# A two-layer decoder on one core: the first layer's gated experts as products of rounded halves, and a ranking by the eight largest

## The chip, the cores and the metric

The kernel runs on one core of one Trainium2 chip. The metric is the device time of one execution in microseconds. The core has five engines with a queue of instructions each: TensorE (PE, matrix products and transposes, its weight loads shown as PEld), VectorE (DVE), ScalarE (ACT), GpSimd (POOL) and SyncE (SP, which here only issues DMA). They wait for one another through semaphores.

## The reference

Four sequences of 512 tokens with 128 features run through two layers, each of self attention, cross attention over 77 context tokens, and experts. The part that changes is the first layer's expert block, in fp32:

```python
scores = x @ w_gate                                   # 8 experts
topk_scores, topk_idx = jax.lax.top_k(scores, 2)
topk_probs = jax.nn.softmax(topk_scores, axis=-1)
gating = sum(one_hot(topk_idx, 8) * topk_probs[..., None], axis=-2)
hidden = silu(einsum('bsd,edm->ebsm', x, w_g)) * einsum('bsd,edm->ebsm', x, w_u)   # m = 176
y = einsum('bse,ebsd->bsd', gating, einsum('ebsm,emd->ebsd', hidden, w_d))
x = x + y                                             # x on the right: the layer norm of x
```

The second layer's experts (16, of which 4 count, hidden width 512, gelu) are ranked in the same way, with distances to keys in the logits.

## The kernel before

The four sequences are done in two rounds of two slots. A round has stages A (self attention), B (cross attention), C (the 8 experts), D (the second layer's quantised self attention), E (its cross attention, no loop of its own) and F (the 16 experts). Each stage is a loop of steps, written out for every engine: in a step an engine does its share of the software pipeline (the product of step i, the evacuation of step i-1 and so on) and then the pieces that a table (`PIECES`, filled by `_place(stage, step, ...)`) puts at that step. A piece is a small job that belongs to a neighbouring stage or to the other slot: the transposes of the normalised input (`T`), gate logits (`gate`), the ranking (`rank0` to `rank2`), the softmax over the chosen (`gate2`), the transposes of the gates (`gateT`), the transposes and the addition of the output (`Y`), the projections of stage D (`Q`, `K`, `V`). The order of each engine is what is written; nothing is scheduled at run time but the waits.

Stage C treats the 8 x 176 = 1408 hidden units as 11 tiles of 128, for both slots: 22 steps. In a step TensorE makes the gate product (L856) and the up product (L860), both 128 x 128 times 128 x 512 in fp32, spreads the gates over the hidden units with a bf16 product (L861), and adds the down product of two steps before into one bank (L869). ScalarE takes the silu of the gate product (L1109) and at the end of a slot copies the sum (L1113). VectorE multiplies silu by the up product (L1466) and, for the step before, by the spread gates (L1473). GpSimd has nothing in C but the normalisation for stage D. Each fp32 product is two instructions of TensorE (two passes).

Stage F has 128 steps. Its operands are split into two halves: a rounded one in fp32r, made by ScalarE for the weights (L1120) and by GpSimd for the hidden values (L1688), and the difference, made by VectorE (L1394, L1527). A product is then three products of halves (L924 to L926 up, L936 to L938 down).

The ranking compares each logit with each other one in arrays of 8 x 8 or 16 x 16 per token: equal, times "comes earlier", greater, their sum, and the sum over the others (L1347, L1350, L1352, L1355, L1357). In stages D and F its three parts stand at steps of their own.

SP loads all weights of stage C at the start. In stage B GpSimd multiplies each pair's probabilities by a mask (L1642), once in each of 16 pairs; the exponential of ScalarE releases it.

## Time and profile before

| | |
|---|---|
| median of 3 runs | 1434.62 us (1429.91 to 1441.93) |
| profiled execution | 1438.01 us, span 1436.3 us |
| granted TensorE clock, mean | 0.959 |
| PE busy | 1250.1 us, 87% |
| PEld busy | 766.7 us, 53% |
| DVE busy | 984.5 us, 69% |
| ACT busy | 790.2 us, 55% |
| POOL busy | 619.7 us, 43% |

The share of an engine over the whole span is an average over stages with different bounds. The rows are therefore read by stage: round one has stage A up to about 160 us, B to 270, C to 339, D to 502, F to about 705, and round two repeats it. In rows in order of time the first number is the start and the second the duration in microseconds; in square brackets stand the idle time of the engine in front of the instruction and who ended it. Successive matmuls overlap in the rows: the distance from start to start is what one costs. The clock column is a share of 2.4 GHz; 0.5 is 1.2 GHz.

### The profile page before, as it was taken

The numbers are of one execution on the slowest core, as the hardware profiler recorded it, in microseconds if no ns is written. First come the engines' busy times: TensorE is split into PE (matmuls) and PEld (weight loads), VectorE is DVE, ScalarE is ACT, GpSimd is POOL, SyncE is SP. The second block draws the span as 40 slices with busy tenths as digits, with TensorE's granted clock in tenths as the row PEclk, the third lists the DMA queues.
The fourth block names the chain that finished last, engine by engine and source line by source line (L and its number), as shares of the span: only waits on it lengthen the run. The fifth ranks groups of instructions, "written<-read, shape, count | busy, mean of one in ns | idle before, by whom it ended". The sixth has DMA issues, their size and how long they took to land.

```text
span 1436.3 us, 22195 instructions
## 1 busy us (share of the span) xinstructions
PE 1250.1 (87%) x6737; PEld 766.7 (53%) x6827; DVE 984.5 (69%) x2559; ACT 790.2 (55%) x1565; POOL 619.7 (43%) x1007
## 2 busy tenths in 40 slices
PE   8999999997776687999888989999977676889997
PEld 3344566543444365777633445665434343657775
DVE  6666544466886668888766765435568866688887
ACT  1555344335986655666525643444268776556664
POOL 4224201104887544555622232011158875445553
PEclk9899999999999899999989999999999987999999
DMA  7000000000000021111100000000000000111111
GB/s 263 1 1 1 1 1 1 1 0 1 2 2 2 16 59 44 45 45 45 47 30 1 2 1 1 1 1 1 0 1 1 2 1 23 52 44 45 45 51 38
DMA packets 18152, 32.93 MB, mean 23 GB/s; under 512 B 1726, under 2 KB 6386, under 8 KB 17906
## 3 DMA queue, kind: packets, MB, share of 16 engines
q1 hardware_dynamic: 18034, 31.51, 7.1%
q8 instruction: 56, 0.92, 0.3%
q14 instruction: 62, 0.51, 0.1%
HBM read 30.45 MB, written 1.05 MB: 22 GB/s over the span
## 4 chain that ended last, share of the span: by engine, by line
PE 60%; POOL 12%; DVE 12%; issue 10%; ACT 4%; DMA 0%; POOLq 0%; DVEq 0%; SPq 0%; ACTq 0%
POOL shared_acf L1654 7%; PE low_banks L809 4%; PE low_banks L936 3%; PE low_banks L938 3%; PE low_banks L937 3%; PE bank L783 3%; PE low_banks L860 2%; PE bank L869 2%; PE low_banks L924 2%; PE bank L770 2%; PE low_banks L856 2%; PE low_banks L926 2%; PE low_banks L925 2%; PE bank L629 2%; PE low_banks L796 2%
## 5 line engine op out<-in xcount | busy, mean ns | idle before, releaser
L1654 POOL TENSOR_SCALAR shared_acf<-shared_acf,drin 128x512 bf16<-128x512 f32 x256 | 184.3, 720 | 55.9 <-DVE drin L1501 35.2
L1134 ACT ACTIVATE shared_acf<-shared_bd 128x512 f32<-128x512 int8 x256 | 160.0, 626 | 60.5 <-POOL shared_acf L1654 56.5
L892 PE MATMUL low_banks<-cb,shared_acf 128*128 128x128 bf16 x1024 | 108.0, 234 | 78.7 <-POOL shared_acf L1654 43.0
L1688 POOL TENSOR_SCALAR hidden_r<-hid_extra 128x512 fp32r<-128x512 f32 x128 | 112.2, 876 | 98.5 <-ACT hid_extra L1148 57.0
L892 PEld LDWEIGHTS low_banks<-cb,shared_acf 128*128 128x128 bf16 x1024 | 75.5, 104 | 144.1 <-POOL shared_acf L1654 83.4
L1423 DVE CUSTOM_DVE_ANT_0 low_banks<-low_banks,cb 128x128 f32<-128x128 f32 (+3 forms) x256 | 118.8, 517 | 24.4 <-PE low_banks L730 24.2
L1688 POOL TENSOR_SCALAR hidden_r<-shared_bd 128x512 fp32r<-128x512 f32 x128 | 95.0, 743 | 91.6 <-ACT shared_bd L1148 84.6
L936 PE MATMUL low_banks<-hidden_r,weights_r 128*128 128x512 f32 x256 | 104.9, 410 | 32.0 <-DVE hidden_r L1527 16.1
L1493 DVE COPY shared_bd<-low_banks 128x512 bf16<-128x512 bf16 x256 | 105.4, 414 | 29.8 <-PE low_banks L892 27.8
L1527 DVE TENSOR_TENSOR hidden_r<-hid_extra,hidden_r 128x512 fp32r<-128x512 f32 x128 | 97.4, 771 | 36.0 <-POOL hidden_r L1688 35.9
L1527 DVE TENSOR_TENSOR hidden_r<-shared_bd,hidden_r 128x512 fp32r<-128x512 f32 x128 | 89.5, 699 | 22.7 <-POOL hidden_r L1688 22.6
L938 PE MATMUL low_banks<-hidden_r,weights_r 128*128 128x512 f32 x256 | 101.1, 395 | 0.0
L937 PE MATMUL low_banks<-hidden_r,weights_r 128*128 128x512 f32 x256 | 100.9, 394 | 0.0
L1148 ACT ACTIVATE shared_bd<-low_banks,small 128x512 f32<-128x512 f32 x86 | 59.3, 689 | 71.0 <-PE low_banks L926 70.7
L1642 POOL TENSOR_TENSOR shared_bd<-shared_bd,cf 128x256 f32<-128x256 f32 x32 | 20.4, 637 | 178.8 <-ACT shared_bd L1094 178.6
L1087 ACT ACTIVATE shared_bd<-low_banks 128x1024 f32<-128x1024 f32 x32 | 32.8, 1026 | 95.8 <-PE low_banks L809 95.8
L1076 ACT ACTIVATE shared_acf<-bank 128x512 f32<-128x512 f32 x132 | 64.6, 525 | 32.4 <-PE bank L718 31.8
L1148 ACT ACTIVATE hid_extra<-low_banks,small 128x512 f32<-128x512 f32 x86 | 59.3, 689 | 38.5 <-PE low_banks L926 38.4
L1630 POOL TENSOR_SCALAR_AFFINE_SELECT shared_acf<-shared_acf 128x256 f32<-128x256 f32 x88 | 34.7, 407 | 105.2 <-ACT shared_acf L1076 104.6
L924 PE MATMUL low_banks<-hidden_r,weights_r 128*128 128x512 f32 x172 | 77.6, 451 | 1.6 <-DVE X L1286 1.6
L936 PEld LDWEIGHTS low_banks<-hidden_r,weights_r 128*128 128x128 f32 x256 | 48.6, 190 | 55.6 <-DVE weights_r L1394 21.3
L906 PE MATMUL bank<-shared_bd,masked_v 128*128 128x512 bf16 x240 | 71.3, 417 | 2.9 <-DVE shared_bd L1493 1.3
(267 smaller groups left out, 3257.4 us busy)
## 6 DMA issues: line engine op xcount, KB each, us to landing
w1F<-in_f_w SPq DMA_DIRECT2D x40, 256.0 KB, 2.7
w2F<-in_f_w SPq DMA_DIRECT2D x40, 256.0 KB, 2.7
X<-in_x SPq DMA_DIRECT2D x4, 256.0 KB, 3.5
wBk<-in_b_wk SPq DMA_DIRECT2D x1, 1024.0 KB, 9.7
out<-shared_acf SPq DMA_DIRECT2D x4, 256.0 KB, 3.4
cf<-in_const_f SPq DMA_DIRECT2D x1, 968.0 KB, 13.0
cb<-in_const_b SPq DMA_DIRECT2D x1, 864.0 KB, 14.6
small<-in_w_small SPq DMA_DIRECT2D x1, 709.0 KB
```

Of the source, the lines that this page charges most:

```text
L892: last = tr(bf_bank(2 + j % 2)[:, k * P:k * P + P], Pb[:, j % 4, k * P:k * P + P], ident_b)
L924: mm(score[i % 3][:], wh, xTh[:, s, :], start=True, stop=False)
L936: mm(bank[2 + g % 2][:], wh, hh[:, j % 3, :], start=(f == 0), stop=False)
L937: mm(bank[2 + g % 2][:], wh, hl[:, j % 3, :], start=False, stop=False)
L938: mm(bank[2 + g % 2][:], wl, hh[:, j % 3, :], start=False, stop=(f == FT1 - 1)).then_inc(rs["f_dn"], 1)
L1134: av(Ed[:, j % 4, :], y8[:, j % 4, :], ACT.Exp, scale=1.0 / GRID, accum_out=dsum[:, j % 4:j % 4 + 1]).then_inc(rs["d_exp"], 1)
L1148: av(hid1[i % 4], score[i % 3][:], ACT.Gelu, bias=b1F[:, e * FT1 + f:e * FT1 + f + 1]) \
L1423: ins = v.tensor_tensor_reduce(both[:, h, :], both[:, h, :], causal_b[:, S - (r + 1) * P:S], -1.0, -NEG, ALU.add, ALU.min, dst[:, h:h + 1])
L1493: v.tensor_copy(PTd[:, n % 2, :, qt * P:qt * P + P], bf_bank(2 + j % 2)[:, 0:S].rearrange("p (t q) -> p t q", t=T)) \
L1527: v.tensor_tensor(hl[:, j % 3, :], hid1[j % 4], hh[:, j % 3, :], ALU.subtract) \
L1654: g.tensor_scalar(Pb[:, j % 4, :], Ed[:, j % 4, :], drin[:, j % 4:j % 4 + 1], 8.0, ALU.mult, ALU.add).then_inc(rs["d_p4"], 1)
L1688: g.tensor_scalar(hh[:, i % 3, :], hid1[i % 4], 1.0, 1.0, ALU.mult, ALU.mult).then_inc(rs["f_hi"], 1)
```

## The change

The first layer's expert weights become fp32r tensors that hold the rounded half. The fp32 weights are loaded in each round into memory that stage A has just left (behind a wait of SP for the last attention product), and GpSimd splits them in six parts during stage B: in round one a rounding copy and a subtraction, in round two the subtraction alone. The input is split too (ScalarE one more copy, VectorE one subtraction), and so are the hidden values: ScalarE rounds (`hh`), GpSimd subtracts (`hl`). Each of the three fp32 products of a step becomes three products of halves. The down product now comes three steps behind, the hidden values have four buffers, and VectorE makes both of its products in one step. VectorE serves the pieces of a step in the following step. Pieces of stage C move to other steps, so that each stands alone.

The ranking becomes: the eight largest logits per token, all but the first K of them overwritten with a huge value, and the K largest found in the logits and replaced by -1e30; `gate2` then keeps what was replaced. Its three parts become one piece, and `gate2` and `gateT` move forward in D and F. The table for "comes earlier" is gone. As the new weight memory covers the value tables of stage A, GpSimd sets their ones and zeros again in stage F.

```diff
+for _i, *_p in ((3, 1, "T"), (4, 1, "gate"), (5, 1, "rank"), (7, 1, "gate2"), (10, 1, "gateT"), (14, 0, "Y")):
+    _place("C", _i, "C", *_p)
+for _i, _p in ((17, "xq"), (19, "T"), (20, "Q"), (22, "K"), (24, "V")):
+    _place("C", _i, "D", 0, _p)
+_place("C", 22 + C_LAG + 2, "C", 1, "Y")
...
                 for rnd in range(ROUNDS):
                     rs = rounds[rnd]
+                    sp.wait_ge(rs["a_pv"], SLOTS * NG)
+                    for dst, src in ((raw0[:, 0:EM], c_g), (raw1[:, 0:EM], c_u), (raw0[:, EM:EM + LOWD], c_d[:, 0:LOWD]),
+                                     (raw1[:, EM:EM + DM - LOWD], c_d[:, LOWD:DM])):
+                        sp.dma_start(dst, src).then_inc(ld_C, 16)
...
-                            mm(bank[i % 2][:], wCg[:, m * P:m * P + P], xnT[:, s, :], start=True,
-                               stop=True).then_inc(rs["c_g"], 1)
+                            at = slice(m * P, m * P + P)
+                            mm(bank[i % 2][:], wCg[:, at], xTh[:, s, :], start=True, stop=False)
+                            mm(bank[i % 2][:], wCg[:, at], xTl[:, s, :], start=False, stop=False)
+                            mm(bank[i % 2][:], wCg_l[:, at], xTh[:, s, :], start=False, stop=True).then_inc(rs["c_g"], 1)
...
-                        j = i - 2
+                        j = i - C_LAG
                         if 0 <= j < SLOTS * MT0:
                             s, m = j // MT0, j % MT0
-                            pe.wait_ge(rs["c_hid"], j + 1)
+                            pe.wait_ge(rs["c_lo"], j + 1)
                             if j == MT0:
                                 pe.wait_ge(rs["c_yc"], 1)
-                            mm(bank[6][:], wCd[:, m, :], hid0[:, j % 3, :], start=(m == 0),
+                            wh = wCd[:, m * D:m * D + D]
+                            mm(bank[6][:], wh, hh[:, j % 3, :], start=(m == 0), stop=False)
+                            mm(bank[6][:], wh, hl[:, j % 3, :], start=False, stop=False)
+                            mm(bank[6][:], wCd_l(m), hh[:, j % 3, :], start=False,
                                stop=(m == MT0 - 1)).then_inc(rs["c_y"], 1)
...
-                                if stage == "F":
+                                if stage in "CF":
                                     av(xTh[:, s, :], b7[:], ACT.Copy)
                                 av(xnT[:, s, :], b7[:], ACT.Copy).then_inc(free, 1)
...
+                        j = i - 1
+                        if 0 <= j < SLOTS * MT0:
+                            act.wait_ge(rs["c_hid"], j + 1)
+                            if j >= 3:
+                                act.wait_ge(rs["c_y"], j - 2)
+                            av(hh[:, j % 3, :], hid0[:, j % 4, :], ACT.Copy).then_inc(rs["c_hi"], 1)
...
+                            for t in range(T):
+                                last = v.max(top8[:, t, :], L[:, t, :])
+                            last.then_inc(rs["rank_step"], 1)
+                            dve.wait_ge(rs["rank_step"], 3 * q + 1)
+                            v.memset(top8[:, :, K:8], -NEG).then_inc(rs["rank_step"], 1)
+                            dve.wait_ge(rs["rank_step"], 3 * q + 2)
+                            for t in range(T):
+                                last = v.match_replace(rest[:, t, :], top8[:, t, :], L[:, t, :], NEG)
+                            last.then_inc(rs["rank_step"], 1)
...
+                        if 0 <= j - 4 < len(c_parts):
+                            hi, raw, lo = c_parts[j - 4]
+                            if j == 4:
+                                pool.wait_ge(ld_C, 64 * (rnd + 1))
+                            if rnd == 0:
+                                chain(g.tensor_scalar(hi, raw, 1.0, 1.0, ALU.mult, ALU.mult))
+                            g.tensor_tensor(lo, raw, hi, ALU.subtract).then_inc(rs["c_w"], 1)
...
-                    norm("D", 0)
+                    for j in range(SLOTS * MT0):
+                        for part in {15: (0,), 16: (1, 2), 17: (3, 4)}.get(j, ()):
+                            norm("D", 0, part)
+                        pool.wait_ge(rs["c_hi"], j + 1)
+                        if j >= 3:
+                            pool.wait_ge(rs["c_y"], j - 2)
+                        g.tensor_tensor(hl[:, j % 3, :], hid0[:, j % 4, :], hh[:, j % 3, :], ALU.subtract) \
+                            .then_inc(rs["c_lo"], 1)
...
+                        if i in VS_AT and rnd + 1 < ROUNDS:
+                            values = Vs[VS_AT.index(i)]
+                            g.memset(values[:, :, :, DK + 1:VC], 0.0)
+                            g.memset(values[:, :, :, DK:DK + 1], 1.0)
```

TensorE, one step in the middle of stage C, before (each fp32 row is two passes on the chip):

```order
L861 MATMUL bank<-GT,cb 128x512
L869 MATMUL bank<-shared_acf,wCd 128x512
L856 MATMUL low_banks<-xnT,wCg 128x512
L860 MATMUL low_banks<-xnT,wCu 128x512
L861 MATMUL bank<-GT,cb 128x512
```

and the same step of the change (`hidden_r` holds the halves `hh`, `hl` and the rounded input, `xTl` the rest of the input):

```order
L873 MATMUL bank<-GT,cb 128x512
L882 MATMUL bank<-hidden_r,wCd 128x512
L883 MATMUL bank<-hidden_r,wCd 128x512
L884 MATMUL bank<-hidden_r,weights_low 128x512
L865 MATMUL low_banks<-hidden_r,wCg 128x512
L866 MATMUL low_banks<-xTl,wCg 128x512
L867 MATMUL low_banks<-hidden_r,weights_low 128x512
L870 MATMUL low_banks<-hidden_r,wCu 128x512
L871 MATMUL low_banks<-xTl,wCu 128x512
L872 MATMUL low_banks<-hidden_r,weights_r 128x512
L873 MATMUL bank<-GT,cb 128x512
```

Between two spread products stand nine products instead of three.

VectorE in stage F, the ranking of slot 1 among the halves of hidden values (L1527) and of weights (L1394), before:

```order
L1335 TENSOR_REDUCE gmax<-Lg 128x4
L1527 TENSOR_TENSOR hidden_r<-hid_extra,hidden_r 128x512
L1345 TENSOR_TENSOR gsub<-Lg,gmax 128x64
L1347 TENSOR_TENSOR cmp<-Lg 128x1024
L1527 TENSOR_TENSOR hidden_r<-hid_extra,hidden_r 128x512
L1394 TENSOR_TENSOR weights_r<-w1F,weights_r 128x512
L1350 TENSOR_TENSOR cmp<-cmp,cf 128x1024
L1352 TENSOR_TENSOR cmp<-Lg 128x1024
L1527 TENSOR_TENSOR hidden_r<-shared_bd,hidden_r 128x512
L1394 TENSOR_TENSOR weights_r<-w2F,weights_r 128x512
L1540 SCALAR_TENSOR_TENSOR shared_acf<-low_banks,small,shared_bd 128x512
L1355 TENSOR_TENSOR cmp<-cmp 128x1024
```

and in the change (L1540 and L1408 are now the halves, L1553 the sum of an expert):

```order
L1355 TENSOR_REDUCE gmax<-Lg 128x4
L1540 TENSOR_TENSOR hidden_r<-hid_extra,hidden_r 128x512
L1361 TENSOR_TENSOR gsub<-Lg,gmax 128x64
L1364 MAX top<-Lg 128x8 x4
L1367 MEMSET top 128x4x4
L1370 MATCH_REPLACE gtop<-top,Lg 128x16 x4
L1540 TENSOR_TENSOR hidden_r<-hid_extra,hidden_r 128x512
L1408 TENSOR_TENSOR weights_r<-w1F,weights_r 128x512
L1540 TENSOR_TENSOR hidden_r<-shared_bd,hidden_r 128x512
L1408 TENSOR_TENSOR weights_r<-w2F,weights_r 128x512
L1553 SCALAR_TENSOR_TENSOR shared_acf<-low_banks,small,shared_bd 128x512
```

The five passes over 1024 elements that stood in three steps are nine small instructions in one.

## Rows read from the trace of the kernel before

**Rows 1.** Windows: length, then busy time of each engine, clock, DMA.

```profile
core 0: us, PE busy (x) PEld busy (x) DVE busy (x) ACT busy (x) POOL busy (x), PEclk, DMA share, GB/s
...
270.70:332.30 61.60, 60.59 (x170) 26.89 (x174) 34.42 (x79) 18.91 (x30) 8.07 (x18) 1.00 0.00 1
...
339.10:500.00 160.90, 114.50 (x824) 64.80 (x838) 123.56 (x399) 123.81 (x337) 123.13 (x182) 0.92 0.02 5
...
548.00:560.00 12.00, 7.36 (x26) 4.76 (x25) 11.93 (x19) 6.99 (x10) 4.09 (x5) 0.91 0.16 45
...
620.00:700.00 80.00, 78.98 (x339) 61.83 (x345) 68.89 (x104) 52.00 (x85) 45.44 (x54) 1.00 0.20 58
```

**Rows 2.** Timeline, one step of stage C (start us, duration us).

```profile
277.25 0.38 PE L861 MATMUL bank<-GT,cb 128*128 128x512 bf16 x1
...
277.46 1.02 PE L869 MATMUL bank<-shared_acf,wCd 128*128 128x512 f32 x2
277.72 0.69 DVE L1466 TENSOR_TENSOR shared_acf<-shared_acf,low_banks 128x512 f32<-128x512 f32 x1 [1.49 <-PE bank L861]
...
278.32 1.02 PE L856 MATMUL low_banks<-xnT,wCg 128*128 128x512 f32 x2
...
278.32 0.68 DVE L1473 TENSOR_TENSOR shared_acf<-shared_acf,bank 128x512 f32<-128x512 f32 x1
...
279.18 1.02 PE L860 MATMUL low_banks<-xnT,wCu 128*128 128x512 f32 x2
...
280.04 0.38 PE L861 MATMUL bank<-GT,cb 128*128 128x512 bf16 x1
```

**Rows 3.** Timeline, two products of halves in stage F.

```profile
518.98 0.39 PE L924 MATMUL low_banks<-hidden_r,weights_r 128*128 128x512 f32 x1
...
519.20 0.39 PE L925 MATMUL low_banks<-xTl,weights_r 128*128 128x512 f32 x1
```

**Rows 4.** Timeline, first and last gate product and end of stage C, round one.

```profile
270.70 1.12 PE L856 MATMUL low_banks<-xnT,wCg 128*128 128x512 f32 x2 [0.85 <-DVE X L1455]
...
332.27 1.08 PE L856 MATMUL low_banks<-xnT,wCg 128*128 128x512 f32 x2
...
334.63 0.69 DVE L1466 TENSOR_TENSOR shared_acf<-shared_acf,low_banks 128x512 f32<-128x512 f32 x1 [1.10 <-PE bank L861]
...
337.99 0.60 ACT L1113 ACTIVATE shared_acf<-bank 128x512 f32<-128x512 f32 x1 [4.01 <-PE bank L869]
338.64 0.66 PE L690 MATMUL bank<-cf,shared_acf 128*128 128x128 f32 x4 [0.69 <-ACT shared_acf L1113]
```

**Rows 5.** GpSimd by line (ns min/median/max), and its fifth mask product of stage B.

```profile
L1642 POOL TENSOR_TENSOR shared_bd<-shared_bd,cf x32: 635/637/641, 166.6 to 974.6; 128x256 f32<-128x256 f32 x32
...
L1688 POOL TENSOR_SCALAR hidden_r<-hid_extra x128: 611/895/1648, 509.6 to 1426.5; 128x512 fp32r<-128x512 f32 x128
...
187.74 0.64 POOL L1642 TENSOR_TENSOR shared_bd<-shared_bd,cf 128x256 f32<-128x256 f32 x1 [5.85 <-ACT shared_bd L1094]
```

**Rows 6.** End of stage A's last attention product; a DMA group with its landing time.

```profile
157.65 0.60 ACT L1068 ACTIVATE shared_bd<-bank 128x512 f32<-128x512 f32 x1 [4.51 <-PE bank L770]
...
w1F<-in_f_w SPq DMA_DIRECT2D x40, 256.0 KB, 2.7
```

**Rows 7.** Timeline, VectorE's ranking in stage F and TensorE behind it.

```profile
548.05 0.65 DVE L1331 SCALAR_TENSOR_TENSOR Lg<-bank,x,cstF 128x16 f32<-128x16 f32 x4
...
550.02 1.21 DVE L1347 TENSOR_TENSOR cmp<-Lg 128x1024 bf16<-128x1024 f32 x1
...
557.55 0.47 PE L936 MATMUL low_banks<-hidden_r,weights_r 128*128 128x512 f32 x1 [3.59 <-DVE shared_acf L1540]
558.03 1.22 DVE L1357 TENSOR_REDUCE masked_v<-cmp 128x64 f32<-128x1024 bf16 x1
```

**Rows 8.** Timeline, TensorE: stage B's gate logits; stage D in the ranking.

```profile
251.09 1.03 PE L683 MATMUL bank<-small,xnT 128*128 128x8 f32 x8 [0.78 <-ACT xnT L1001]
...
479.21 0.44 PE L892 MATMUL low_banks<-cb,shared_acf 128*128 128x128 bf16 x4 [2.38 <-POOL shared_acf L1654]
```

144 lines of the change are left out of this document (62 added, 82 removed).

## The prediction

> **What bounds the kernel now.** I read the windows by stage first, then the order of time inside the stage that is changed, then its two ends, then the places outside it that the change touches. All figures are of one profiled execution, 1438.01 us, 3.4 us above the median of the runs (1434.62).
>
> The windows [rows 1] show stage C (the first layer's gated experts) of the first round with TensorE busy 60.59 of 61.60 us at a granted clock of 1.00, VectorE at 34.4, ScalarE at 18.9, GpSimd at 8.1. TensorE is the bound here and nothing else comes near. The order of time [rows 2] shows why: a step begins with the spread product (0.21 us to the next start), then the down product, the gate product and the up product, each of them one fp32 product in two passes and each 0.86 us to the next start (278.32 to 279.18, for one). From 277.25 to 280.04 is **2.79 us a step** (3 x 0.86 + 0.21). VectorE's two products start 0.47 us behind the spread product and take 0.69 and 0.68, and are long done.
>
> Stage F already does what the change brings to C: a product as three products of rounded halves. There one starts every 0.23 us [rows 3], and a window of 80 us holds 339 of them (0.236 each) at clock 1.00 [rows 1]. So three cost **0.69 us where the fp32 product costs 0.86**.
>
> The ends of stage C in round one [rows 4]: first gate product 270.70, last one 332.27, last VectorE product pair from 334.63, copy of the sum 337.99, transposes 338.64, and with these stage D begins. That is 61.6 + 6.4 = **67.9 us**, twice in the kernel, 9.5% of it.
>
> **The change, part by part.**
>
> *Products in C.* A step becomes nine rounded products and the spread: 10 x 0.228 = 2.28 us, 0.51 less. From the first gate product to the last there are 21 steps. Before: 21 x 2.79 = 58.6, less two downs not yet there (1.7), is 56.9; the remaining 4.7 of the measured 61.6 is served pieces (about 2.8 of TensorE work: transposes, gate logits, the next stage's projections) and about 1.9 of waiting. After: 21 x 2.28 = 47.9, less three downs not yet there (2.05), plus 2.4 of pieces (two projections now fall behind the last gate product) is 48.2, plus the same 1.9 of waiting: 50.2. Waits may grow, since ScalarE, VectorE and GpSimd get more work in a shorter step. VectorE: 1.37 of 2.28. ScalarE: silu and the new rounding copy, 2 x 0.60 (the copy in [rows 4] is of that size) = 1.20. GpSimd: one subtraction of 512 columns; the nearest row is its product of 256 columns, 0.635 to 0.641 us [rows 5], so 1.27 by doubling. All fit. From the spread product's start a half is ready after 0.47 + 0.69 + 0.68 + about 0.7 + about 1.35 = 3.9 us and is used 6.8 us later (three steps), so about 2.9 us of lateness is absorbed; the densest pieces (two table loads and an exponential on ScalarE, the gate arithmetic on VectorE, GpSimd's normalisation in front of three subtractions) come to 2 to 3. I take 0 more, with 0 to 3 per round for the range.
>
> *Tail of C.* From the last gate product: 1.37 to the spread, 0.47 + 1.37 on VectorE, 0.65 rounding, 1.4 subtraction, 0.9 down products; then a piece placed in front of the copy (a projection 0.2 + latency 0.2, ScalarE copy 0.6), 0.65 for the copy of the sum: 7.8 to 8.0 us, against 6.4. Sum of C: 50.2 + 8.0 = 58.2 against 67.9, **-9.7 a round**.
>
> *Transposed input.* ScalarE makes the rounded copy first and the full copy second. In front of the gate logits of slot 0 TensorE already waits 0.78 us for that copy [rows 8], at the end of stage B where it is the bound: **+0.6 a round**. In slot 1 the logits now stand a step later, so nothing there.
>
> *Weights.* Four loads (2112 KB) now wait for the last attention product of stage A, each round, in front of the expert loads in SP's queue, whose first is wanted only late in stage D. That product is done at 157.65; GpSimd comes to the wait after its fourth mask product, 181.9, and is idle until 187.74 [rows 5, 6]. One 256 KB load lands in 2.7 us [rows 6], 95 KB a microsecond; even at that rate, one after another, all are there in 22.3 us, at 180. Cost nothing, by a margin of 2 us before the wait and 5 more before anyone needs GpSimd. The splitting: a rounding copy of 704 columns (about 0.9) and a subtraction (1.75 at the rate of the 256-column row) is 2.7 us in front of each of six mask products, in an idle stretch of 5.85 [rows 5]. Nothing, with 3 us of cover left; without it each would cost 2.7. VectorE's ones and zeros for the value tables are set again by GpSimd in stage F, two short fills: 0 to 2, I take 1 once.
>
> *Ranking.* Sixteen experts: five VectorE passes over 1024 elements, in stage F 1.21 us the first and 1.22 the last, 5.94 together [rows 7]. In place of them nine small instructions. Their cost is in no row. The nearest, four operations on 16 columns, take 0.65 together [rows 7]: 0.16 each, 1.5 for nine. Bounds 1.3 and, if each took the 0.65, 5.9. I take 1.5, as operand sizes are the same; VectorE saves 4.4 us in each place. The Trainium skill (VectorE: DVE Perf Modes, section Two Vector instructions with no wait between them) has a value load and a match-replace as two instructions; by it there are 13, 2.1 us, and the sum below would be smaller by about 2. In stage F VectorE is busy 11.93 of 12 us around the ranking and TensorE 7.36 [rows 1], and TensorE stands 3.6 us there [rows 7]: nearly all of it comes back, **-4.0 a round** (0 to 5.5, since the clock was 0.91 in that window against 1.00 later). In stage D TensorE stands 2.38 us in one place of the ranking [rows 8], but GpSimd and ScalarE are as full as VectorE (123 to 124 of 160.9 us each, [rows 1]): **-2.5 a round** (0 to 4.4). Eight experts: 2.0 of 256-element passes against 1.5, nothing.
>
> *Sum.* A round: -9.7 + 0.6 - 4.0 - 2.5 = -15.6; two: -31.2; with the fills -30.2. 1438.0 - 30.2 = 1407.8 against this execution, 1404.4 against the median. I say **1405 us**, -2.1%.
>
> **Rivals.**
>
> *A. C's waits eat part, and the ranking was hidden.* The late pieces cost 3 us a round more, and what VectorE no longer does in D and F was covered by GpSimd or by waits on weights. For it: D's three engines are equally full, and the order of pieces on VectorE is one step behind. Against it: the saturated window in F. Price: 2 x 3 + 2 x 4.5 = 15; time 1420, with anything from 1413 on.
>
> *B. GpSimd's subtraction becomes C's bound; slower than before.* In stage F GpSimd's rounding of 512 columns takes 0.61 at best and 1.65 at worst [rows 5], 2.7 times as long, while VectorE subtracts. If that stretch held for the new subtraction it would take 2.7 x 1.27 = 3.4 us a step. It decides from 2.28 us on, and from 2.28 + 30/44 = 2.96 us the whole kernel gains nothing. At 3.4: 44 x 1.12 = 49, 1454 us. Against it: GpSimd's mask products in stage B stay within 0.635 and 0.641 over 32 instances while VectorE works on PSUM, and VectorE's two products in C each read one operand from PSUM [rows 2]. The Trainium skill (SBUF — State Buffer, section SBUF: two separate sides) gives a port lock between the two engines, for VectorE operations with both inputs in SBUF or in a two-port mode; the rows agree, and by it only the once-per-slot subtraction of the input and some pieces would hold GpSimd.
>
> *C. The weights land late.* Were the four loads as slow as at the start of the kernel or worse, each microsecond beyond 187.7 would be one of stage B, per round. At 35 us from issue: 2 x 5 = 10, 1415 us. Against it: no other traffic then.
>
> *D. The rounded products don't run at stage F's pace in C,* since each is preceded by a wait or a clock that falls in a hole (F's window of 12 us shows 0.91). Halfway, 2.5 us a step: +10, 1415 us.
>
> **Chances.** Forecast 0.64 (own range 1393 to 1413), A 0.20, B 0.05, C 0.04, D 0.07. Range: low end, the forecast with no waiting in C (4 less) and the ranking at its full bounds (2 x 3.4), and the spread of the runs shown (some 5 below their median): 1390. High end, A with its full price and a little: 1423. About 2 in 10 lie outside. Changes of 1% (14 us) can be told from none: faster than 1420.3 has 0.84, within 1% 0.10, slower 0.06.
>
> **What would show it.** In the new profile: step from spread product to spread product in C 2.28 us at clock 1.00; stage C from first gate product to the transposes 58 us a round; GpSimd's subtraction near 1.3 us, and no stall of TensorE on it; GpSimd's splitting in B with no later mask product; the nine ranking instructions near 1.5 us and no stand of 3.6 us in F after them. I am wrong if GpSimd's subtraction is over 2.28 us, if TensorE stands in C for the halves, if B grows by more than 1 us a round, or if D and F keep their lengths.

## The result, and the profile after

The changed kernel takes **1429.95 us** (median of 20 runs, 1424.73 to 1435.95) where the kernel before takes 1437.46 (20 runs, 1429.88 to 1446.12): ratio 0.9942, 95% interval 0.9921 to 0.9962. That is 0.6% faster, some 8 us, where 30 were forecast. The prediction of 1405 us and its range from 1390 are wrong: 1429.95 lies above the range's end of 1423.

A stage's length is read here from its first product to the first one of the next stage (C ends with stage D's first score product; F with its own last down product, 7.5 us ahead of the next round's first product), in us, from one profile each:

| | A | B | C | D | F |
|---|---|---|---|---|---|
| before, round 1 / 2 | 141.6 / 143.1 | 111.9 / 111.9 | 68.4 / 68.4 | 163.5 / 163.8 | 217.6 / 213.8 |
| changed, round 1 / 2 | 141.6 / 147.1 | 112.2 / 114.3 | 69.6 / 65.3 | 162.3 / 162.8 | 214.6 / 209.9 |

C, from which 19.4 of the forecast's 30 us were to come, gives 2.0. The windows of stage C in the changed kernel, both rounds, and stretches of ten microseconds within it (columns as in [rows 1]: stretch, length, then PE, PEld, DVE, ACT, POOL busy, and the granted clock):

```profile
269.50:339.10 69.60, 61.82 (x250) 44.19 (x256) 42.61 (x92) 32.88 (x56) 36.54 (x40) 0.89 0.00 1
290.00:300.00 10.00, 7.03 (x28) 4.99 (x28) 6.94 (x15) 4.39 (x9) 3.85 (x3) 0.84 0.00 0
310.00:320.00 10.00, 10.00 (x45) 7.38 (x45) 7.50 (x19) 4.58 (x8) 6.28 (x10) 1.00 0.00 1
320.00:330.00 10.00, 7.36 (x25) 4.79 (x24) 6.07 (x7) 2.83 (x5) 5.71 (x6) 0.70 0.00 0
984.90:1050.20 65.30, 57.51 (x250) 41.19 (x256) 42.65 (x92) 32.88 (x56) 36.57 (x40) 0.97 0.00 1
```

The kernel before, the same stage in round one:

```profile
270.70:339.10 68.40, 66.02 (x184) 29.09 (x189) 37.28 (x83) 20.71 (x33) 8.07 (x18) 1.00 0.00 1
```

TensorE's work has shrunk as forecast, but it now stands 7.8 us in each round (69.60 - 61.82, 65.30 - 57.51) where it stood 2.4, and in the stretches in which it stands the granted clock is below 1.00. Between them all is as it should be. TensorE's products of one step, in order of time (start, duration; the step is from L865 to L865):

```profile
305.18 0.39 PE L865 MATMUL low_banks<-hidden_r,wCg 128*128 128x512 f32 x1
305.41 0.39 PE L866 MATMUL low_banks<-xTl,wCg 128*128 128x512 f32 x1
...
307.03 0.40 PE L883 MATMUL bank<-hidden_r,wCd 128*128 128x512 f32 x1
307.26 0.39 PE L884 MATMUL bank<-hidden_r,weights_r 128*128 128x512 f32 x1
307.49 0.40 PE L865 MATMUL low_banks<-hidden_r,wCg 128*128 128x512 f32 x1
```

307.49 - 305.18 is **2.31 us a step** at clock 1.00, 2.28 forecast, 2.79 in [rows 2]. The loss is at two places. The first is the second slot's gates, before that slot's first gate product (step 11 of 22):

```profile
292.69 1.29 POOL L1671 TENSOR_TENSOR hidden_r<-shared_bd,hidden_r 128x512 fp32r<-128x512 f32 x1 [0.30 <-ACT hidden_r L1134]
292.69 0.18 DVE L1380 RECIPROCAL gsum<-gsum 128x4 f32<-128x4 f32 x1
292.90 1.12 DVE L1381 TENSOR_TENSOR gres<-gexp,gsum 128x32 f32<-128x32 f32 x1
...
294.27 0.19 DVE L1388 TENSOR_TENSOR gres<-gres,Gs 128x32 f32<-128x32 f32 x1
...
295.18 0.40 PE L692 MATMUL bank<-cb,Gs 128*128 128x128 bf16 x4 [0.73 <-DVE Gs L1385]
...
296.60 0.63 ACT L1134 ACTIVATE hidden_r<-shared_bd 128x512 fp32r<-128x512 f32 x1 [3.13 <-DVE shared_bd L1485]
297.13 0.58 ACT L1066 ACTIVATE GT<-bank 128x512 bf16<-128x512 bf16 x1
...
297.82 0.76 PE L865 MATMUL low_banks<-hidden_r,wCg 128*128 128x512 f32 x1 [2.24 <-issue]
...
302.67 0.63 PE L866 MATMUL low_banks<-xTl,wCg 128*128 128x512 f32 x1
303.10 0.62 PE L867 MATMUL low_banks<-hidden_r,weights_low 128*128 128x512 f32 x1
```

VectorE's multiplication of 32 columns takes 1.12 us; its sister at 294.27, with two inputs as well, takes 0.19. It ends at 294.02, 0.04 after GpSimd's subtraction, which had started 0.21 us ahead of it. TensorE stands 0.73 us for the gates and then 2.24 for their transposed copy, which on ScalarE stands behind a rounding that waits for VectorE (the row says "issue" and names no engine; e5 below shows the wait). After it the products are 0.43 us apart (302.67 to 303.10), a clock of half, until 303.5.

The second place is stage D's quantised input, which VectorE makes in the last third of C:

```profile
321.78 2.66 POOL L1671 TENSOR_TENSOR hidden_r<-shared_bd,hidden_r 128x512 fp32r<-128x512 f32 x2
321.85 1.48 DVE L1295 TENSOR_SCALAR shared_bd<-xn 128x512 int8<-128x512 f32 x1 [1.36 <-POOL xn L1610]
323.36 1.37 DVE L1296 CAST shared_bd<-shared_bd 128x512 bf16<-128x512 int8 x1
...
324.78 0.61 PE L629 MATMUL bank<-cb,shared_bd 128*128 128x128 bf16 x4 [2.65 <-DVE shared_bd L1296]
```

VectorE first waits 1.36 us for the normalised input, which GpSimd makes between its subtractions, and then both of its instructions take over a microsecond beside two subtractions (below, without these, 0.42 and 0.43). TensorE stands 2.65 us. In the tail of C it stands 0.95 us for the last subtractions and 1.18 us for the copy of the sum (the same 1.18 in e2 below):

```profile
335.77 0.51 PE L882 MATMUL bank<-hidden_r,wCd 128*128 128x512 f32 x1 [0.95 <-POOL hidden_r L1671]
```

Outside C, GpSimd's splitting of the weights, and the ranking and the gate logits of stage B:

```profile
179.61 0.64 POOL L1662 TENSOR_TENSOR shared_bd<-shared_bd,cf 128x256 f32<-128x256 f32 x1 [4.09 <-ACT shared_bd L1109]
180.22 0.78 POOL L1658 TENSOR_SCALAR wCg<-masked_v 128x704 fp32r<-128x704 f32 x1
181.08 1.68 POOL L1659 TENSOR_TENSOR weights_low<-masked_v,wCg 128x704 fp32r<-128x704 f32 x1
186.09 0.64 POOL L1662 TENSOR_TENSOR shared_bd<-shared_bd,cf 128x256 f32<-128x256 f32 x1 [3.33 <-ACT shared_bd L1109]
...
249.84 1.06 PE L689 MATMUL bank<-small,xnT 128*128 128x8 f32 x8 [1.18 <-ACT xnT L1016]
...
257.35 0.36 DVE L1364 MAX8 top<-Lg 128x8 f32<-128x8 f32 x4
257.79 0.08 DVE L1367 MEMSET top<- 128x24 f32 x1
257.90 0.09 DVE L1370 MATCH_VALUE_LOAD gtop<-top,Lg 128x8 f32 x1
257.98 0.15 DVE L1370 MATCH_REPLACE8 gtop<-top,Lg 128x8 f32<-128x8 f32 x1
```

The weights are there, and GpSimd is idle again for 3.33 us before the next mask product. The logits wait 1.18 us, 0.78 in [rows 8]. Stage B is 0.4 us longer in round one and 2.4 in round two: the same 0.4, another 0.4 in front of C's first gate product (1.22 us for VectorE's sum instead of 0.85), and 1.6 us of slower products behind the logits, where the granted clock is 0.89 over 15 us. The other runs have this fall in some executions and not in others (B of round two is 112.6 us without it). A ranking runs from 257.35 to 258.54.

### The profile page after: what moved, and what is told of

It is laid out like the page before. It is cut to its first block, busy times and chain, and to the rows that moved or that the text cites. A ratio compares the mean times of both kernels' runs of the same rounds, so it can differ in the third digit from the quotient of the medians.

```text
span 1430.0 us, 22721 instructions
## 1 busy us (share of the span) xinstructions
PE 1233.9 (86%) x6867; PEld 792.5 (55%) x6959; DVE 985.3 (69%) x2629; ACT 814.4 (57%) x1611; POOL 702.8 (49%) x1073
## 4 chain that ended last, share of the span: by engine, by line
PE 59%; POOL 13%; DVE 12%; issue 11%; ACT 5%; another core or an unknown queue 0%; POOLq 0%; DVEq 0%; ACTq 0%
POOL shared_acf L1681 6%; PE low_banks L815 4%; PE low_banks L951 4%; PE low_banks L953 3%; PE low_banks L952 3%; PE bank L789 3%; PE low_banks L939 2%; PE bank L776 2%; PE low_banks L941 2%; PE low_banks L940 2%; PE bank L635 2%; POOL xn L1610 2%; PE low_banks L736 2%; PE bank L837 2%; PE low_banks L802 2%
## 5 line engine op out<-in xcount | busy, mean ns | idle before, releaser
L1681 POOL TENSOR_SCALAR shared_acf<-shared_acf,drin 128x512 bf16<-128x512 f32 x256 | 178.6, 698 | 58.4 <-DVE drin L1514 37.6
L1719 POOL TENSOR_SCALAR hidden_r<-shared_bd 128x512 fp32r<-128x512 f32 x128 | 99.0, 774 | 89.6 <-ACT shared_bd L1169 84.4
L1540 DVE TENSOR_TENSOR hidden_r<-hid_extra,hidden_r 128x512 fp32r<-128x512 f32 x128 | 96.4, 765 | 34.6 <-POOL hidden_r L1719 34.6
L1540 DVE TENSOR_TENSOR hidden_r<-shared_bd,hidden_r 128x512 fp32r<-128x512 f32 x128 | 89.4, 699 | 24.5 <-POOL hidden_r L1719 24.3
L1169 ACT ACTIVATE shared_bd<-low_banks,small 128x512 f32<-128x512 f32 x86 | 59.3, 690 | 67.2 <-PE low_banks L941 66.9
L1102 ACT ACTIVATE shared_bd<-low_banks 128x1024 f32<-128x1024 f32 x32 | 32.8, 1024 | 96.9 <-PE low_banks L815 96.9
L1671 POOL TENSOR_TENSOR hidden_r<-shared_bd,hidden_r 128x512 fp32r<-128x512 f32 x44 | 56.8, 1297 | 50.7 <-ACT hidden_r L1134 50.6
```

Of the source, the lines that this page charges most:

```text
L1169: av(hid1[i % 4], score[i % 3][:], ACT.Gelu, bias=b1F[:, e * FT1 + f:e * FT1 + f + 1]) \
L1540: v.tensor_tensor(hl[:, j % 3, :], hid1[j % 4], hh[:, j % 3, :], ALU.subtract) \
L1681: g.tensor_scalar(Pb[:, j % 4, :], Ed[:, j % 4, :], drin[:, j % 4:j % 4 + 1], 8.0, ALU.mult, ALU.add).then_inc(rs["d_p4"], 1)
L1719: g.tensor_scalar(hh[:, i % 3, :], hid1[i % 4], 1.0, 1.0, ALU.mult, ALU.mult).then_inc(rs["f_hi"], 1)
```

## The experiments

Ratios are to runs of the kernel before on the same chip, in square brackets the 95% interval. Stage lengths are given for round 1 / round 2.

**Theory one:** in C, GpSimd's subtraction (1.29 us in each step of 2.31) holds a port that certain VectorE instructions need, and delays the normalisation in the same queue; both make VectorE late at two places, where TensorE then stands, and the clock falls behind the stands. **Rivals:** the chain through ScalarE (two table loads of 1.28 us) is what is late; the clock falls by itself; the ranking gives nothing.

**e1_rank_only.** The kernel before, the ranking alone:

```diff
-for _k in range(3):
-    _place("C", 5, "C", 1, f"rank{_k}")
+_place("C", 5, "C", 1, "rank")
...
+                            for t in range(T):
+                                last = v.match_replace(rest[:, t, :], top8[:, t, :], L[:, t, :], NEG)
```

> The kernel before with the new ranking alone (and its pieces' places in stages D and F); stage C keeps its fp32 products. If the ranking gives what the stages of the changed kernel show (D 1.3 and 1.0 us shorter, F 3.0 and 3.9), this kernel is 9 us below the kernel before, 1428 us, and the products of rounded halves are worth nothing or cost a little; D and F have the lengths of the changed kernel (162.5 and 212 us). Rival: the gain in D and F came from elsewhere (where the clock fell), then it stays within 2 us of the kernel before.

Measured: 0.9922 [0.9895, 0.9949], 11 us (7 to 15 by the interval). C 68.1 / 68.1, D 160.6 / 161.3, F 213.0 / 210.3; A of round two 152.0. By the times the ranking alone gives as much as the whole change: the products of rounded halves, as built, are worth nothing that these runs can tell.

**e2_narrow.** GpSimd's subtraction on 8 columns instead of 512; the low half of the hidden values is left out, the high half goes into the product in its place:

```diff
-                        g.tensor_tensor(hl[:, j % 3, :], hid0[:, j % 4, :], hh[:, j % 3, :], ALU.subtract) \
+                        g.tensor_tensor(hl[:, j % 3, 0:8], hid0[:, j % 4, 0:8], hh[:, j % 3, 0:8], ALU.subtract) \
-                            mm(bank[6][:], wh, hl[:, j % 3, :], start=False, stop=False)
+                            mm(bank[6][:], wh, hh[:, j % 3, :], start=False, stop=False)
```

> The changed kernel with GpSimd's subtraction cut from 512 columns to 8; the low half of the hidden values is left out, the down product takes the high half twice, so TensorE's work is unchanged. Theory one (GpSimd's 1.30 us instructions hold the port that VectorE's small instructions and its two passes of the quantised input want, and put off the normalisation): VectorE's instruction of 1.12 us goes back to 0.2, the two of 1.48 and 1.37 to 0.42, TensorE stands less than 1 us at each of the two places, stage C is 60 us or less a round instead of 69.6 and 65.3, and the kernel is 10 to 18 us below the changed one. Rival (the table loads of ScalarE and the length of the chain hold TensorE, the port is a side matter): C shortens by less than 3 us a round. Rival (the clock falls in C of itself): no stall and yet a granted clock under 1.00, gain under 5 us.

Measured: 0.9817 [0.9772, 0.9862]. C 58.4 / 58.4; to the transposes, where the forecast's 58.2 ends, it is 57.9. The windows of stage C, and VectorE's groups within it in round one (idle before in the last column):

```profile
272.80:331.10 58.30, 55.14 (x254) 40.10 (x255) 38.75 (x92) 32.87 (x56) 12.56 (x40) 1.00 0.00 1
974.50:1032.80 58.30, 55.14 (x254) 40.09 (x255) 38.76 (x92) 32.87 (x56) 12.55 (x40) 1.00 0.00 1
```

```profile
L1296 DVE CAST shared_bd<-shared_bd 128x512 bf16<-128x512 int8 x1 | 0.4, 427 | 0.0
L1295 DVE TENSOR_SCALAR shared_bd<-xn 128x512 int8<-128x512 f32 x1 | 0.4, 420 | 0.0
L1381 DVE TENSOR_TENSOR gres<-gexp,gsum 128x32 f32<-128x32 f32 x1 | 0.2, 191 | 0.0
```

The three held instructions take 0.43, 0.42 and 0.19 us, clock 1.00 all through. One stand of 1.80 us before the second slot's first gate product stays:

```profile
299.80 0.47 PE L865 MATMUL low_banks<-hidden_r,wCg 128*128 128x512 f32 x1 [1.80 <-issue]
```

At the last down products TensorE waits 0.18 us for GpSimd where the changed kernel waits 0.95. So in the changed kernel's order GpSimd's subtraction costs C 5 to 11 us a round (69.6 and 65.3 against 58.4 here, 66.9 and 63.7 in e11), by the port, by its own length and by the clock together; e2 does not part them. ScalarE's table loads are still there, so they do not make what went. They do lie ahead of the 1.80 us that stay: behind the second load VectorE waits 2.00 us for silu, just before the gates.

**e3_halves.** The subtraction in two instructions:

```diff
+                        for c in (slice(0, S // 2), slice(S // 2, S)):
+                            last = g.tensor_tensor(hl[:, j % 3, c], hid0[:, j % 4, c], hh[:, j % 3, c], ALU.subtract)
+                        last.then_inc(rs["c_lo"], 1)
```

> The changed kernel with GpSimd's subtraction made in two instructions of 256 columns. Theory one, with a lock that lasts as long as one instruction: VectorE's held instructions wait for one of 0.64 instead of 1.29 us: 1.12 becomes 0.8 at most, 1.48 and 1.37 become 1.1 at most; each of the two stands of TensorE shrinks by about 1 us, 2 to 6 us for the kernel. Rival (the lock is taken again at once by the second instruction, since both stand ready in GpSimd's queue): the same durations of 1.1 to 1.5, and a time within 2 us of the changed kernel, or slower by the second instruction's start, 0.1 us a step off the path.

Measured: 0.9937 [0.9912, 0.9963], as the changed kernel; C 67.5 / 66.4. The timeline at the second slot's gates and at the quantised input:

```profile
295.16 1.44 POOL L1672 TENSOR_TENSOR hidden_r<-shared_bd,hidden_r 128x256 fp32r<-128x256 f32 x2 [0.15 <-ACT hidden_r L1134]
295.52 0.43 DVE L1381 TENSOR_TENSOR gres<-gexp,gsum 128x32 f32<-128x32 f32 x1
295.99 0.65 DVE L1385 CAST Gs<-gres 128x32 bf16<-128x32 f32 x1
```

```profile
324.48 2.76 POOL L1672 TENSOR_TENSOR hidden_r<-shared_bd,hidden_r 128x256 fp32r<-128x256 f32 x4
324.55 2.98 DVE L1295 TENSOR_SCALAR shared_bd<-xn 128x512 int8<-128x512 f32 x1 [1.62 <-POOL xn L1610]
327.56 0.43 DVE L1296 CAST shared_bd<-shared_bd 128x512 bf16<-128x512 int8 x1
```

The rival's time holds; its durations hold at neither place. At the gates the product of 32 columns is held 0.43 us instead of 1.12, as it gets in between the two halves, but then the cast behind it is held by the second half (0.65 us, 0.18 alone), and the stand of TensorE goes from 0.73 to 0.65 only. At the quantised input four subtractions of 0.72 us stood ready in GpSimd's queue, and VectorE's instruction got in after the last of them, 2.98 us; the stand of TensorE there grew from 2.65 to 3.35 us. In the changed kernel the same instruction, with two subtractions of 512 columns ready, had got in after the first (1.48 us), and the second took 1.44 us instead of 1.26. So shorter instructions gave nothing here; how many of GpSimd's instructions one of VectorE's has to wait for, these runs leave open.

**e4_xq_later.** Stage D's input quantised where GpSimd's queue has gaps:

```diff
-for _i, _p in ((17, "xq"), (19, "T"), (20, "Q"), (22, "K"), (24, "V")):
+for _i, _p in ((19, "xq"), (21, "T"), (22, "Q"), (24, "K"), (26, "V")):
...
-                        for part in {15: (0,), 16: (1, 2), 17: (3, 4)}.get(j, ()):
+                        for part in {16: (0,), 17: (1, 2), 18: (3, 4)}.get(j, ()):
```

> The changed kernel with stage D's input quantised two steps later (19 instead of 17, and what follows it moved by two steps) and GpSimd's normalisation for it one step later, so that it waits for nothing when GpSimd comes to it. Theory one: the wait of 1.36 us of VectorE for the normalised input goes, the two held instructions stay long, and the stand of 2.65 us of TensorE at the second place shrinks to 1 or less; the tail grows by up to 1; 2 to 5 us less for the kernel, more where the clock then stays at 1.00 (stage C of round one 65 instead of 69.6). Rival (lock alone makes the stand, the wait was covered): the stand stays above 2 us, time within 2 us of the changed kernel.

Measured: 0.9865 [0.9817, 0.9913], C 63.8 / 62.7. The stand of 2.65 is gone, and so is the hold that was expected to stay: the instructions take 0.47 and 0.43 us, as they fall into a gap between two subtractions. From the last gate product to stage D it takes 9.1 us, with two stands of 0.69 and 0.91 us for the last projections. The stands of 0.73 and 2.23 us for the gates are as before.

**e5_late_wait.** From here to e8 each kernel has the edits of the one above. TensorE waits for the transposed gates where they are read:

```diff
                             if m == 0:
                                 pe.wait_ge(rs["f_xl"], s + 1)
-                                pe.wait_ge(rs["piece_free"], NTH["C", s, "gateT"] + 1)
...
+                            if m == 0:
+                                pe.wait_ge(rs["piece_free"], NTH["C", s, "gateT"] + 1)
                             mm(bank[4 + i % 2][:], spread0[:, m * P:m * P + P], GT[:, s, :], start=True,
```

> The kernel of e4_xq_later, and in it TensorE waits for the second slot's transposed gates just ahead of the spread product that reads them, no longer ahead of that slot's first gate product. In e4 TensorE stands 0.73 us for the gates and then 2.23 until the transposed copy is made. Six products (1.38 us) can now run in the second stand. If that wait is what makes it: stand 0.9 instead of 2.23, C shorter by 1.3 us a round and by a little more where the clock fell behind it, 3 to 5 us for the kernel. Rival (TensorE waits there for silu's or VectorE's results, late as they are, and not for the gates): the stand only moves to the next product, gain under 1 us a round.

Measured: 0.9848 [0.9816, 0.9881], C 60.0 / 59.9. The stand is not 0.9 but two of 0.28 and 0.18 us, and C is 3.8 and 2.8 us shorter than in e4, about twice what the stand was worth: behind it the clock falls less (0.95 over stage C of round one in e4, 0.98 here). By the times e4 and e5 can't be told apart.

**e6_early_gates.** Ranking, gates and transposes of the second slot a step earlier:

```diff
-for _i, *_p in ((3, 1, "T"), (4, 1, "gate"), (5, 1, "rank"), (7, 1, "gate2"), (10, 1, "gateT"), (14, 0, "Y")):
+for _i, *_p in ((3, 1, "T"), (4, 1, "gate"), (4, 1, "rank"), (6, 1, "gate2"), (9, 1, "gateT"), (14, 0, "Y")):
```

> The kernel of e5_late_wait, and in it the second slot's ranking stands in step 4 instead of 5, its normalised gates in 6 instead of 7 and their transposes in 9 instead of 10. Theory one (the port held by GpSimd's subtraction makes the gates late, once, and the change had put their transposes in the step just ahead of their use): both stands at that place go, the held instruction stays long but now costs nothing, clock 1.00 through the stage, C 60 us or less a round before the tail's share, 59 to 61 in all; 3 to 6 us below e5. Rival (ScalarE's two table loads and VectorE's burst of 2 us make the chain late wherever they stand): a stand of 1 us or more appears at another product of steps 7 to 9.

Measured: 0.9859 [0.9837, 0.9881], C 59.6 / 59.7. C has the length expected, the time is not 3 to 6 us below e5. The stand for the gates is still 0.71 us: they are a step earlier and so are the transposes.

**e7_short_tail.** The end of C closer:

```diff
-for _i, _p in ((19, "xq"), (21, "T"), (22, "Q"), (24, "K"), (26, "V")):
+for _i, _p in ((19, "xq"), (21, "T"), (22, "Q"), (23, "K"), (24, "V")):
-_place("C", 22 + C_LAG + 2, "C", 1, "Y")
+_place("C", 22 + C_LAG, "C", 1, "Y")
```

> The kernel of e6_early_gates with the last two projections of stage D's first slot in steps 23 and 24 (24 and 26 before) and the transposes of the second slot's sum in 25 (27 before). In e4 the transposes wait 0.91 us for the copy of the last projection, and the projections for each other. Expected: the tail from the last gate product of C to stage D 8.2 us instead of 9.1, 1 to 2 us for the kernel. Rival (the tail is set by the last subtraction, the last down product and the copy of the sum): no change.

Measured: **0.9830 [0.9806, 0.9855]**, 1413.56 us. C 59.2 / 59.2, half a microsecond a round less than e6. From the last gate product to stage D it takes 9.05 us where 8.2 were expected (9.5 in e6). Its windows of stage C:

```profile
269.40:328.50 59.10, 56.20 (x249) 40.44 (x255) 40.78 (x92) 32.73 (x56) 36.55 (x40) 0.99 0.00 1
976.00:1035.20 59.20, 56.31 (x250) 40.55 (x256) 40.81 (x92) 32.74 (x56) 36.57 (x40) 0.99 0.00 1
```

GpSimd is as busy as in the changed kernel (36.55 us), and TensorE stands 2.90 us, not 7.8. This version beats both kernels: its interval lies below the changed kernel's. It also lies below e1's: with the stands covered, the products of rounded halves are worth something, 8.9 us a round in C (68.1 to 59.2), 13 us in the times.

**e8_swap.** The roles of stage F: GpSimd rounds, VectorE subtracts.

```diff
-                        g.tensor_tensor(hl[:, j % 3, :], hid0[:, j % 4, :], hh[:, j % 3, :], ALU.subtract) \
-                            .then_inc(rs["c_lo"], 1)
+                        g.tensor_scalar(hh[:, j % 3, :], hid0[:, j % 4, :], 1.0, 1.0, ALU.mult,
+                                        ALU.mult).then_inc(rs["c_hi"], 1)
...
+                            v.tensor_tensor(hl[:, j % 3, :], hid0[:, j % 4, :], hh[:, j % 3, :], ALU.subtract) \
+                                .then_inc(rs["c_lo"], 1)
```

> The kernel of e7_short_tail with the roles of stage F in C: GpSimd rounds the hidden values (one input), VectorE subtracts (two inputs), ScalarE only makes silu. Theory one: GpSimd then is a victim of the port (its rounding 0.6 to 1.65 us as in stage F), VectorE is never held for 1.1 us or more, but VectorE has 3 x 0.69 = 2.05 of a step of 2.31 us and 8 us of served pieces a round, so it becomes the bound of C: 62 to 64 us a round, 3 to 8 us above e7. Rival (the engine that subtracts doesn't matter while the stands are covered): within 2 us of e7.

Measured: 0.9840 [0.9812, 0.9867], by the times the same as e7; C 60.1 / 60.2, 1 us a round longer. VectorE is busy 52.8 of 60.1 us and still not the bound. Its own groups and GpSimd's in that stage (round one):

```profile
L1490 DVE TENSOR_TENSOR hidden_r<-shared_bd,hidden_r 128x512 fp32r<-128x512 f32 x22 | 15.6, 707 | 1.2 <-POOL hidden_r L1676 1.2
...
L1676 POOL TENSOR_SCALAR hidden_r<-shared_bd 128x512 fp32r<-128x512 f32 x22 | 20.0, 910 | 24.8 <-DVE shared_bd L1483 22.9 <-PE bank L885 1.9
```

The rival holds: once the stands are covered, it matters little who subtracts. GpSimd is now the one that is lengthened, 0.91 us on average for what takes 0.61 at best [rows 5].

**e9_gates_t10.** e7 with the transposes of the gates in step 10:

```diff
-(6, 1, "gate2"), (9, 1, "gateT")
+(6, 1, "gate2"), (10, 1, "gateT")
```

> The kernel of e7_short_tail with the second slot's transposed gates back in step 10. In e7 TensorE still stands 0.71 us ahead of them, for VectorE's last cast of the gates, in each round; since e5 the wait for the copy behind them stands ahead of the spread product only. If the step is the whole cause: no stand there, 1.4 us less for the kernel, too little to tell by the times but plain in the trace; C 58.4 us. Rival (the copy is then too late for the spread product of the next step): the stand moves to the spread product, up to 1 us, and C stays 59.1 or grows.

Measured: 0.9816 [0.9780, 0.9853], C 59.5 / 59.1 (58.4 expected). The stand of 0.71 goes and one of 1.47 appears at another product, on VectorE's hidden value:

```profile
292.85 0.50 PE L869 MATMUL low_banks<-hidden_r,wCu 128*128 128x512 f32 x1 [1.47 <-DVE shared_bd L1486]
```

Neither theory named this product, and nothing is gained. VectorE's products for the experts stand behind its gate work, in which the 32-column product is held again (1.11 us); whichever product TensorE makes next receives the lateness.

**e10_gates_only.** The changed kernel with the edits of e5 and e6 but not those of e4.

> The changed kernel with both repairs of the second slot's gates (the wait just ahead of the spread product; ranking, gates and transposes a step earlier) and nothing moved in what stage D wants. With e4_xq_later, which has the other repair alone, it splits the loss in C between the two places. If the two are separate: the first place's stands go (3.0 us a round, and the clock behind them), the second stays as it is (stand 2.65 us, held instructions of 1.48 and 1.37 us), C is 65.5 us in a round where the clock falls and 62.5 where it doesn't, time 5 to 8 us below the changed kernel, 1422 to 1426. If one stand hides the other (VectorE late once is late for both): less than 3 us.

Measured: 0.9855 [0.9814, 0.9896], C 63.4 / 61.8, with the second place as it was:

```profile
315.43 0.40 PE L629 MATMUL bank<-cb,shared_bd 128*128 128x128 bf16 x4 [2.66 <-DVE shared_bd L1297]
```

The two places are separate: each edit takes away the stand of its own place and leaves the other's as it was (2.65 and 2.66 us, 2.24 and 2.23 us). In lengths, mending the second alone (e4) takes 5.8 and 2.6 us off C, mending the first alone 6.2 and 3.4; added to each other they are 12.0 and 6.0, and both together with the tail (e7) take off 10.4 and 6.1. These sums go by the first profile of the changed kernel; by its second one (e11) C is up to 2.8 us shorter to begin with, so they bear no finer reading. By the times e4 is 0.9 to 1.8% faster than the kernel before and e10 1.0 to 1.9%: they can't be told apart. The profiled execution of e10 is 4.7 us and more below its others; its stage A of round one has 136.8 us, less than in any other profile, and round two 146.3.

**e11_after_again** and **e12_before_again.** Both kernels unchanged, for a second profile each.

> The changed kernel once more, for a second profile. In its first profile stage A of round two takes 147.1 us, in the profile of the kernel before 143.1, and in those of its variants 135.3 to 149.4 with low granted clock in other stretches. If that is chance of the execution and not of the change, A of this profile differs from 141.6 and 147.1 by some us in one round at least, while C is again 69.6 and 65.3 within 2 us and D and F are again within 1 us of 162.5, 214.6 and 209.9. If A's second round is slow because of the change, it is 147 again.

> The kernel before once more, for a second profile: A in its two rounds 141.6 and 143.1 in the first one. By chance of the execution they differ now by some us, between 135 and 149; stages C are 68.4 us each again, D 163.7, F 217.6 and 213.8 within 1 us. If the stages C, D and F move too, the differences between single profiles that I read stage by stage mean less than I took them for.

Measured, changed kernel again: A 141.0 / 146.7, B 112.2 / 114.3, C 66.9 / 63.7, D 162.0 / 162.8, F 213.8 / 210.0. Kernel before again: A 143.7 / 152.1, B 111.9 / 111.9, C 68.4 / 68.4, D 166.3 / 163.9, F 218.0 / 213.2. A of round two in the changed kernel, first and second profile:

```profile
723.60:870.70 147.10, 130.94 (x812) 61.68 (x822) 93.22 (x351) 68.99 (x136) 40.68 (x111) 0.93 0.02 5
719.00:865.70 146.70, 131.85 (x820) 60.93 (x821) 93.47 (x351) 68.89 (x136) 40.52 (x111) 0.93 0.02 5
```

and in the kernel before, first and second profile:

```profile
727.80:870.90 143.10, 127.75 (x811) 60.08 (x821) 93.24 (x351) 68.79 (x136) 40.25 (x111) 0.95 0.03 8
732.80:884.90 152.10, 138.38 (x820) 64.22 (x821) 93.31 (x351) 68.89 (x136) 40.53 (x111) 0.88 0.03 8
```

By e11's own words A would be slow because of the change, as it is 147 again. The kernel before decides it: with the same work of VectorE (93.24 and 93.31 us) its A lasts 143 or 152 us, with the clock at 0.95 or 0.88. In the fourteen profiles of this case A's second round takes 143.1 to 152.7 us and its first 136.8 to 144.2, with the lower clock in the longer ones (the figures of 135.3 and 149.4 in the expectation of e11 leave out the first products of the round in two profiles, which have 146.3 and 152.0). The 4 us that A seemed to lose by the change are no more than the kernel before differs from itself. The expectation for C was within 2 us, and it was missed by 0.7 in round one: the stands are the same to 0.03 us, but the clock behind them is 0.95 over the stage, not 0.89:

```profile
268.80:335.70 66.90, 59.09 (x255) 42.14 (x256) 42.64 (x92) 32.87 (x56) 36.59 (x40) 0.95 0.00 1
980.00:1043.70 63.70, 55.92 (x255) 40.16 (x255) 42.65 (x92) 32.88 (x56) 36.60 (x40) 1.00 0.00 1
```

For the kernel before the expectation of 1 us was missed for D (166.3 for 163.5) and met for F (218.0 and 213.2 for 217.6 and 213.8). So differences of A and D between single profiles mean less than I took them for; those of F hold within 1 us for each kernel, and those of C, 68.4 in four rounds of the kernel before, hold. C gains 1.6 and 4.7 us a round here, and at clock 1.00 throughout 4.7 is what it has.

## Why the prediction was wrong, step by step

The forecast lies 24 us below the changed kernel's profile. By stages, two rounds together: C gave 2.0 of 19.4 us, D 2.2 of 5, F 6.9 of 8; B grew by 2.8 where 1.2 were forecast; A, with nothing in the sum, took 4.0 more, by chance as far as e12 shows; 1.7 came from the time ahead of the first product.

- **The step in C, right.** 2.31 us for 2.28.
- **Waits in C, "I take 0 more, with 0 to 3 per round": this step failed.** TensorE stands 7.8 us a round; with the subtraction out of the way (e2) it stands 3.2 and C takes the length that the sum has (57.9 to the transposes for 58.2; the changed kernel 68.7 and 64.8). The 4.6 more are 2.65 at the quantised input, 1.2 at the second slot's gates (0.73 + 2.24 against 1.80) and 0.8 in the tail (0.95 against 0.18 for the last subtractions). The working weighed the pieces' lateness (2 to 3 us) against a reserve of 2.9 as if their instructions kept the durations they had before. The reserve is also that of the halves alone, and in mid-stage TensorE never stood for a half; it stood for the gates and for the quantised input, whose uses are nearer. Three of the pieces' instructions grew from 0.19, 0.42 and 0.43 to 1.12, 1.48 and 1.37 us. The "1.9 of waiting" carried over from before is a misreading too: [rows 1] have TensorE idle 1.01 us there (61.60 - 60.59). It did little harm, as pieces and waiting were both carried over.
- **The clock, not in the sum: this failed too.** It stood only in rival D, as a pace. Behind the stands it fell, and TensorE's own work became 61.8 and 57.5 us instead of 55.1 (first profile), 59.1 and 55.9 (second): 1 to 7 us a round. Each microsecond of standing so cost up to two and a half. It need not: in round two of the second profile, with the same stands, the clock was 1.00 throughout.
- **Rival B, dismissed for a wrong reason.** The subtraction itself is 1.26 to 1.45 us, the 1.27 of the working, and never the bound. The argument looked only at what would hold GpSimd. In these traces it is VectorE that is held. The Trainium skill (SBUF — State Buffer, section SBUF: two separate sides) says of the two engines that whichever starts first keeps the shared pair of ports for its instruction and the other waits, VectorE's side being two inputs in SBUF or a two-port mode. The rows agree: held were a product of two SBUF operands and two one-input passes from SBUF to SBUF; never held were VectorE's 44 products a round with one operand in PSUM (0.65 to 0.69 us with the subtraction and without) or, in e3 and e7, the reciprocal and the ranking's instructions. Only e3's quantised input goes further than the rule: there the wait lasted over four of GpSimd's instructions.
- **A wait set by the new order, not seen.** The change moved the second slot's transposed gates from step 9 to step 10, and the wait for them stands ahead of the first gate product of step 11, a transpose and a copy too early: 1.80 us even in e2. The working moved the logits and the ranking and not this. e5 shows it by moving the wait alone.
- **Tail of C, "7.8 to 8.0" to the transposes.** 7.9 in round two (1041.8 to 1049.7), 8.5 in round one; 6.9 in e2, without the subtraction. Right. In e2 a body 0.8 us longer than forecast (51.0 for 50.2) makes up for the shorter tail, so its 57.9 for 58.2 is in part luck.
- **Gate logits in B, +0.6.** The wait grew by 0.4 (0.78 to 1.18), right; B as a whole grew by 2.4 us in round two, beyond the 1 us that the prediction named as a sign of being wrong, mostly by the clock behind that wait. **Weights:** loaded in time (each load lands 4 to 7 us after its issue, where 22 us were allowed for all four) and split in the idle stretch, cover of 3.3 us left, 3 forecast. Right.
- **Ranking.** Nine instructions at 1.5 us. The trace has thirteen, since each replacement has a load in front of it, and they take 1.2 us, because they overlap. The Trainium skill (VectorE: DVE Perf Modes, section Two Vector instructions with no wait between them) has them as two instructions; the trace agrees with that, and the 2.1 us worked out with it were too many. What it gives was right where nothing else was changed: e1 has D 3.0 and 2.4 us shorter (2.5 forecast), F 4.6 and 3.5 (4.0 forecast; 5.0 and 2.9 against the second profile of before), and 11 us in the times for 13 in the sum. The stand of 3.59 us in F is 0.91 in the changed kernel, with another of 1.62 for the gates. In the changed kernel D is only 1.2 and 0.9 us shorter. Why, stays open; the profiles of D differ among themselves by up to 2.8 us (163.5 and 166.3 for the same round of the same kernel).
- **Rivals.** A, late pieces at 3 us a round with 1420 us, had the lateness, but not its cause nor its price (C is 10.5 and 6.6 us over the forecast); it also had the ranking as hidden, which is wrong. C did not come about. Of D the falling clock came about, behind stands; its step of 2.5 us did not.

The range was too narrow for the same reason: its upper end took rival A's 3 us of waiting, with no clock behind it.

## What to carry to other kernels

Work given to an idle GpSimd is not free for VectorE: list the VectorE instructions beside it that read two SBUF operands or convert from SBUF to SBUF, and take their durations as GpSimd's instruction longer, or, at worst, as the whole run of instructions that stands ready in its queue. Put them where that queue has a gap; cutting GpSimd's instruction in two did not help here. When a step is shortened, count every wait that moves nearer to its use, place each wait at the instruction that reads, and allow for a stand of TensorE a slower clock behind it.

## What the runs showed of the hardware

- A VectorE product of 32 columns with both operands in SBUF: 0.19 us alone, 1.12 beside GpSimd's subtraction; the fp32-to-int8 pass of 512 columns 0.42 and up to 2.98; the int8-to-bf16 cast 0.43 and 1.37. GpSimd's subtraction keeps its 1.26 to 1.30 us, but for the one of 1.44 in front of which VectorE got in.
- Where several of GpSimd's instructions stand ready, VectorE got in after the first of two (1.48 us beside two of 1.26 and 1.44; 0.43 beside two of 0.73), or only after the last of four of 0.72 (e3, 2.98 us).
- The kernel before, executed twice, has stage A of round two at 143.1 and 152.1 us (granted clock 0.95 and 0.88) and D of round one at 163.5 and 166.3; the changed kernel has C of round one at 69.6 and 66.9 (0.89 and 0.95). Differences of this size between single profiles say nothing of an edit.
- Ranking instructions over 8 or 16 columns: maximum of eight 0.14 to 0.17 us, value load 0.08 to 0.09, replacement 0.15 to 0.16; a replacement starts 0.08 us behind its load, and the whole ranking takes 1.2 us.
